# Two graph attention layers on one core: VectorE's and ScalarE's pass loops written out in full

**Profile.** The page is one execution under the profiler, slowest core; times in us unless marked ns, Lnnn a source line. Parts: engine busy times, 40 slices in busy tenths (PEclk is TensorE's granted clock), DMA queues, the critical chain, the costliest instruction groups (busy, mean ns, idle before and its releaser), DMA issues.

```text
span 1086.3 us, 32694 instructions
## 1 busy us (share of the span) xinstructions
PE 1035.8 (95%) x13096; PEld 889.1 (82%) x13096; DVE 916.0 (84%) x1850; ACT 818.4 (75%) x671; POOL 1.6 (0%) x8
## 2 busy tenths in 40 slices
PE   6989999999999999999999989999999999999996
PEld 2459999999999999999454449999998999998542
DVE  4578999999999999998796357899997999888676
ACT  1269999999999999990344269798887997893451
POOL 0000000000000000000000000000000000000000
PEclk9989999999999999999999999999999999999999
DMA  8851111111111111101621110010000100001422
GB/s 348 358 228 41 41 41 41 41 41 41 42 40 41 41 41 41 41 13 35 180 78 69 51 58 22 21 41 21 21 22 21 41 21 21 31 12 43 114 78 77
DMA packets 21270, 70.62 MB, mean 65 GB/s; under 512 B 2864, under 2 KB 3760, under 8 KB 16656
## 3 DMA queue, kind: packets, MB, share of 16 engines
q1 hardware_dynamic: 20704, 68.37, 17.4%
q10 hardware_dynamic: 432, 0.30, 0.1%
HBM read 60.07 MB, written 8.59 MB: 63 GB/s over the span
## 4 chain that ended last, share of the span: by engine, by line
PE 57%; DVE 19%; issue 12%; DMA 5%; ACT 5%; DVEq 2%; SPq 1%; ACTq 0%
PE psum L1065 37%; DVE arena L745 7%; DMA arena<-adjT 5%; PE psum L1027 5%; PE psum L1135 4%; ACT arena L470 4%; DVE num L771 3%; PE psum L1201 3%; DVE arena L732 2%; PE psum L1178 2%; PE psum L1056 2%; PE psum L1098 2%; DVE arena L761 1%; DVE w_proj L761 1%; PE psum L1060 1%
## 5 line engine op out<-in xcount | busy, mean ns | idle before, releaser
L470 ACT ACTIVATE arena<-arena,thr_unit 128x1024 uint8<-128x1024 f32 (+1 forms) x480 | 693.7, 1532 | 3.4 <-DVE thr_unit L697 3.2
L1065 PE MATMUL psum<-arena 128*128 128x100 bf16 (+1 forms) x8704 | 655.2, 226 | 24.1 <-DVE arena L761 10.3
L1065 PEld LDWEIGHTS psum<-arena 128*128 128x128 fp8e4 x8704 | 604.1, 96 | 29.3 <-issue 28.8
L745 DVE SCALAR_TENSOR_TENSOR arena<-arena,near 128x512 uint32<-128x512 uint32 (+1 forms) x512 | 278.8, 552 | 18.3 <-ACT arena L470 16.1
L1056 PE MATMUL psum<-arena 128*128 128x200 bf16 x1024 | 158.4, 251 | 3.5 <-DVE arena L727 3.5
L1060 PE MATMUL psum<-arena,near 128*128 128x100 bf16 x1024 | 150.2, 207 | 0.0
L1065 PE MATMUL psum<-arena,w_proj 128*128 128x100 bf16 x1536 | 145.5, 206 | 0.0
L761 DVE TENSOR_SCALAR arena<-arena 128x256 uint32<-128x256 uint32 (+1 forms) x352 | 115.3, 327 | 30.7 <-DVE arena L745 3.8
L771 DVE TENSOR_REDUCE num<-psum 128x132 f32<-128x396 f32 (+1 forms) x256 | 127.7, 561 | 7.4 <-PE psum L1065 7.4
L1027 PE MATMUL psum<-w_proj,feat 128*128 128x512 f32 x256 | 114.5, 603 | 7.4 <-DMA w_proj<-w_seq 7.4
L1065 PEld LDWEIGHTS psum<-arena,w_proj 128*128 128x128 fp8e4 x1536 | 107.9, 95 | 0.0
(11 more groups left out here) (78 smaller groups left out, 580.4 us busy)
## 6 DMA issues: line engine op xcount, KB each, us to landing
arena<-adjT SPq DMA_DIRECT2D x16, 1024.0 KB, 11.1
arena<-rows SPq DMA_DIRECT2D x16, 1024.0 KB, 4.7
arena<-rows SPq DMA_DIRECT2D x16, 512.0 KB, 3.7
arena<-x SPq DMA_DIRECT2D x16, 256.0 KB, 2.8
x_keep<-arena SPq DMA_DIRECT2D x16, 256.0 KB, 2.1
arena<-x_keep SPq DMA_DIRECT2D x16, 256.0 KB, 2.8
out<-arena SPq DMA_DIRECT2D x16, 256.0 KB, 2.1
feat<-xT SPq DMA_DIRECT2D x3, 1024.0 KB, 14.0
```

Of the source, the lines that this page charges most:

```text
L470: nc.scalar.activation(firsts(lay, t).bitcast(u8), row(lay, s % 2), ACT.Identity, bias=thr_unit[:, s % 2, 0, t:t + 1], scale=BIG)\
L745: nc.vector.scalar_tensor_tensor(out=tile, in0=tile, scalar=SIGNS, in1=near(lay, s, t).bitcast(u32), op0=ALU.bitwise_xor, op1=ALU.bitwise_ ...
L1065: last = nc.tensor.matmul(bank_out(lay, it, m, m + 1), tiles[m][:, at], src[:, m, :], start=(first and i == 0), stop=(t == T - 1), skip_gr ...
```

**Timings so far.**

| | before |
|---|---|
| median of three runs | 1088.79 us |
| the profiled execution | 1088.39 us |
| its span | 1086.3 us |
| TensorE matmul busy | 1035.8 us (95%) |
| VectorE busy | 916.0 us (84%) |
| ScalarE busy | 818.4 us (75%) |
| instruction queues, packets | 105 and 29 |

**Computes.**

```python
# layer 0 (16 heads); layer 1 is the same with 8 heads, then elu and four dense layers
seq = (x @ W_seq).reshape(N, H, DH)
score1 = jnp.einsum('nhd,d->hn', seq, a1)
score2 = jnp.einsum('nhd,d->hn', seq, a2)
scores = jax.nn.leaky_relu(score1[:, :, None] + score2[:, None, :], negative_slope=ALPHA)
scores = scores + (1.0 - adj)[None, :, :] * MASK_VAL
attn = jax.nn.softmax(scores, axis=-1)
hidden = jnp.einsum('hij,jhd->ihd', attn, seq).reshape(N, D_IN)
hidden = jax.nn.elu(hidden @ W_out + b_out)
x = _layernorm(x + hidden)
```

**Modification.** In both functions the loop on the chip over passes 1 to `Q - 2` becomes a loop of the program's builder, so that each pass has its own instructions, with the pass number a constant. The work and its order on each engine are the same.

```diff
@@ compares(lay, v_left), ScalarE @@
                 for s in range(lay.SB):
                     unit(0, s, early if s == 0 else 0)
-                with act.Fori(1, lay.Q - 1, 1) as q:
+                for q in range(1, lay.Q - 1):
                     for s in range(lay.SB):
                         unit(q, s)
                 for s in range(lay.SB):
@@ attention(lay, part), VectorE @@
                 for s in range(SB):
                     unit(0, s)
-                with dve.Fori(1, lay.Q - 1, 1) as q:
+                for q in range(1, lay.Q - 1):
                     for s in range(SB):
                         unit(q, s)
                 for s in range(SB):
```

**Estimate beforehand.** VectorE was taken to pace layer 0 and TensorE layer 1. Removing layer 0's jumps (1.3 us) and exit (0.3 us) and layer 1's jump (2.3 us) was to gain 3.9 us: 1084.9 us, range 1082.8 to 1087.2.

**After the run.** About level: a run takes 0.45% less time than it did.

The kernel with the loops written out takes 1083.19 us, the median of five runs (1082.89 to 1083.24). The kernel before, run again beside it, has 1087.62 us over all its five runs. The ratio is 0.9955, with a 95% interval from 0.994 to 0.9969; by the medians 4.4 us are gone. The span of the profiled execution falls from 1086.3 to 1081.4 us.

What follows compares the result with a forecast made beforehand.

Steps and rivals of the forecast that it cites:

- The step that failed: Layer 1: removing VectorE's one jump back, a 3.92 us stall, was to gain 2.3 us, the sum of TensorE's waits.
- the loading of the longer straight code: VectorE and ScalarE get more instructions to load; no stall was expected, as the written-out first passes show none.
- the exit of layer 0's loop: Layer 0: the stretch leaving VectorE's loop takes 27.72 us against 27.33; removing the exit was to gain about 0.3 us.
- Reading the releaser: Layer 1: the trace names ScalarE as releaser of VectorE's 3.92 us stall; the prediction took it for the jump back.
- The term of layer 1: One jump back of VectorE removed, worth 2.3 us: TensorE's waits of 1.0, 0.9 and 0.4 us.
- The term of layer 0: Five jumps back of VectorE removed at about 0.26 us (1.3 us), plus the loop's exit (about 0.3 us).
- the written-out first passes: Straight code already in the kernel before the loops; it showed no loading stall, and layer 0's stretch there took 27.33 us.
- The fear of the longer programs: Layer 0: straight programs run out of loaded instructions, stopping VectorE twice for 3.92 us: 1092.7 us; slower had chance 0.06.
- The strongest way to end slower: Layer 0: VectorE, without slack, stops 2 x 3.92 us for instructions, a loss of 3.9 us; slower had chance 0.06.
- the stretch that it calls written out: Layer 0, said to lie before the loop: it takes 27.33 us, so straight code is no faster within a unit.

**Why the prediction was right in its mechanism, and where its sizes were off.**

**Main cause, shown.** The gain is VectorE's jumps back, above all a single one in layer 1. The loop's body there is 536 instructions long by the trace, and at the jump VectorE stood still for 3.92 us. With VectorE's loop alone written out the kernel took 1083.08 us, no more than the full change's 1083.19 us; with ScalarE's alone it took 1087.58 us, the time of the kernel before (1086.61 us in that session, ratio 1.0008 with an interval that holds 1), and the stall was still there with 3.99 us.

**The step that failed.** The prediction priced that jump at 2.3 us, by adding up the waits that the trace lists for TensorE; it measured 2.8 us. It also put the loading of the longer straight code at nothing, and 0.3 us on the exit of layer 0's loop; the runs showed an exit that costs nothing, and in straight code a pause worth 0.4 us, which stood behind the loop before the change and at the first crossing after it.

**Reading the releaser.** The prediction did not believe the trace, which names ScalarE's compare as the one that released VectorE, because ScalarE's compares ran on without a gap and the one needed had ended some 4 us before. That step held: the same releaser is named when ScalarE has no loop. A named releaser is only the last event among those that the wait needed; one that was there long before releases nothing. The trace of the kernel before has a more direct sign, which the prediction did not use: the instructions of the loop's own line, L867, on VectorE's sequencer, the part that branches and waits. At the long jump the branch starts at 816.0 us and the next instruction at 819.9 us. Between them the trace has no entry of VectorE, and what belongs to the wait for ScalarE comes behind. The second pair is a short jump of layer 0 (count, ns, first and last start):

```profile
L867 DVEq COMPARE_BRANCH  x1: 63/63/63, 816.0 to 816.0; - x1
L867 DVEq FUSED_REGOPS  x1: 63/63/63, 819.9 to 819.9; - x1
```

```profile
L867 DVEq COMPARE_BRANCH  x1: 63/63/63, 178.7 to 178.7; - x1
L867 DVEq FUSED_REGOPS  x1: 63/63/63, 179.0 to 179.0; - x1
```

**Why one jump costs 0.27 us and another 3.9 us.** The prediction took both sizes from the trace and gave no reason. What decides is the length of the body. With layer 0's passes made four units long, and the body 504 instructions in place of 255, its one jump cost 3.8 us (31.09 in place of 27.32 us), and the kernel got 2.2 us slower although four of five jumps were gone. During layer 0's loop (150 to 450 us) the second instruction queue, q14, carried a single packet before the change and 8 after it, so the short body was not loaded anew in each pass (the table of DMA queues for that stretch, before and then after; packets, megabytes, share):

```profile
q14 instruction: 1, 0.01, 0.0%
```

```profile
q14 instruction: 8, 0.07, 0.1%
```

At the long jump a packet of that queue falls into the idle (818.10 to 818.42 us). So it is in all five long jumps of the four kernels that have one: exactly one packet lies between the branch and the next instruction, which comes 1.2 to 1.5 us after the packet's end. At the short jumps no packet does, and the next instruction comes 0.29 to 0.34 us after the branch. That VectorE waits for exactly this packet is therefore the likely reading, though not shown: the records do not say which instructions a packet holds. The Trainium skill, "Runtime: NRT & Kernel Launch", section "Instruction fetch mechanics", says that a taken branch whose target is outside the engine's small window of loaded instructions has to fetch the page of the target first. The trace agrees as far as it goes: 3.9 us and a packet in the idle at the long jump, 0.27 us and no packet at the short one.

**The term of layer 1 was too small.** The 2.3 us were TensorE's three listed waits, 1.0, 0.9 and 0.4 us. From the second unit of layer 1 to its last drains the change saved 2.8 us: it stood 2.1 us ahead at the copy of thresholds near 670 us and 4.9 us ahead at the drain near 950 us. TensorE's matmuls per time say the same: two units with 523 matmuls took 46.60 us, and at the rate after the change take 43.9 us. The busy time of matmuls is modelled, and the listed waits left 0.4 to 0.5 us out. The distance between the same marks in two traces, or matmuls per time, is the better measure.

**The term of layer 0 was right in its sum, in part by luck.** Predicted were 1.6 us, measured 1.5 us: from the third copy of thresholds to the last of the layer it took 357.18 us before and 355.71 us after. The five jumps at 0.26 to 0.31 us are gone (1.4 us), and with them 0.15 us in the first looped pass. The 0.3 us for the loop's exit were put on the wrong thing. At the exit, where the branch is not taken (453.29 us), VectorE's next instruction comes after 0.10 us; the extra 0.4 us of that stretch are a pause of 0.54 us in the straight code behind the loop, at a place where VectorE otherwise idles for 0.15 us. Written out, the same kind of pause comes at the first crossing instead and makes that stretch 0.36 us longer, so that the two cancel. VectorE's timeline of the kernel before, then after:

```profile
456.55 0.43 DVE L761 TENSOR_SCALAR arena<-arena 128x512 uint32<-128x512 uint32 x1 [0.54 <-DVE arena L745]
```

```profile
126.20 0.43 DVE L761 TENSOR_SCALAR arena<-arena 128x512 uint32<-128x512 uint32 x1 [0.51 <-DVE arena L745]
```

In both a packet of the second instruction queue starts 0.67 us after the pause's end, and so it does after the other pauses of this length in the units of these two kernels (before the change at 695.40 us, after it at 762.71 us). So they seem to belong to the loading of straight code, which the prediction had put at nothing because the written-out first passes show no stall; no run tested it.

**The fear of the longer programs did not come true.** The strongest way to end slower was that the straight programs run out of loaded instructions and stop VectorE for 3.9 us twice. Apart from that first crossing the stretches of layer 0 that were compared take 27.33 us, and no idle over 0.6 us is on VectorE in the units that the loop had held. Straight code had its packets in time, but for such half-microsecond pauses.

**Two readings that were not quite right.** The 27.33 us that the prediction gives to two compares half a unit apart are a whole unit, from one compare to the same one in the next unit. And the stretch that it calls written out, from 106.46 us, already enters the loop at 123.8 us. Neither changes the sum: after the change all of it is straight code, and its units still take 27.33 us.

**The sum.** Layer 0's 1.5 us and layer 1's 2.8 us make 4.3 us, where 3.9 us was forecast; the medians of the direct comparison differ by 4.4 us. The time of 1083.19 us lies 1.7 us under the 1084.9 us forecast. Some 1.2 us of that is the base, which is no merit or fault of the mechanism: the kernel before, 1088.79 us when the forecast was made, has a median of 1087.62 us over its five runs. The start of the kernel moves by a microsecond from run to run too: the third copy of thresholds lies between 103.2 and 105.2 us in kernels that have nothing changed ahead of it. The profiled spans differ by 4.9 us because the two executions had 0.9 us between them by then (104.13 and 103.27 us), 0.2 us of it given back by the start of layer 1's units.

**What to carry to other kernels.**

A loop on the chip can be free in its arithmetic and still cost at the jump: compare the same stretch with and without a crossing, for each loop, because a short body here cost 0.27 us and a long one 3.9 us. In a trace that records the sequencer, look at the time from the branch to the next instruction. A stall longer than an engine's slack reaches the engine that sets the pace: here 3.9 us on VectorE cost TensorE 2.8 us, while ScalarE's jumps cost nothing that the time shows (1087.58 us without them, 1086.61 us with them). Where writing out is too long, a shorter body may be the other way: the loop of 255 instructions cost only 1.5 us over six passes. That a shorter body helps in layer 1 was not tried.

**What the runs showed of the hardware that was not expected.**

The jump's price moved with what the DMA did beside it. With a 0.52 MB load in flight in the same microseconds VectorE stood still for 3.92 us (3.99 and 3.63 us in two other kernels); with the load issued later, 2.84 us, and the instruction packet started 1.03 us after the branch in place of 2.09 us. Instruction packets seem to share the way with data; one execution of each kernel was read. And the unchanged TensorE showed modelled busy time over 0.4 to 0.5 us of lost work: its listed waits come to 2.3 us, its matmuls per time to 2.7 us, the distance between marks to 2.8 us.
